# Two graph layers on one core: batches from stacked sums, earlier index loads, places loaded once a turn

## The diff under test

Layer 0's batches no longer transpose x on TensorE: sums and turned x stand above one another in `nodes0`, one VectorE copy takes both, and the projection multiplies with stacked weights `W_sum_x`, the bias coming by a matmul of its own. The residual rows are loaded one batch ahead. ScalarE makes all copies of A, B and AT, of which VectorE made a part. In layer 1 the index loads stand four groups behind in SyncE's loop over a ring of seven, so that the load for group u + 3 stands in the step of group u. The places of the sums' windows are prepared in `start_off` and loaded into seven registers once a turn. `picked_up` is a semaphore of its own for the picked tile, and the picks stand ahead of the waits for the gather and the add.

```diff
-ZERO_COLS = 790
+ZERO_COLS = 395
+IDX_BEHIND = 4
 ...
-            for u in range(RING):
-                sp.wait_ge(added[u], n_pass * TURNS + 1)
-            carry_wait(sp)
+            def load_idx(t, u, m):
+                sp.wait_ge(added[u], m)
+                sp.dma_start(idx[:, u, :], src_v(t, u)).then_inc(idx_in[u], 16)
+            for v in range(RING - IDX_BEHIND):
+                load_idx(0, v, n_pass * TURNS + 1)
 ...
                     for u in range(RING):
-                        sp.wait_ge(added[u], m)
-                        sp.dma_start(idx[:, u, :], src_v(t, u)).then_inc(idx_in[u], 16)
+                        v = (u - IDX_BEHIND) % RING
+                        if u < IDX_BEHIND:
+                            load_idx(t, v, m)
+                        else:
+                            load_idx(t + 1, v, m + 1)
 ...
             # ScalarE
+            def load_next_batch(dram, s):
+                act.reg_mov(next_batch, s + 1)
+                act.reg_alu(next_batch, next_batch, BATCHES - 1, op=ALU.min)
+                act.dma_start(x_b[:], batch_v(dram, act.snap(next_batch, min_val=0, max_val=BATCHES - 1))
+                              ).then_inc(res_in, 16)
 ...
             def batch0(s, c, m):
-                act.dma_start(x_b[:], batch_v(x, s)).then_inc(res_in, 16)
                 root(c)
 ...
+                load_next_batch(x, s)
                 act.wait_ge(AB_done, s + 1)
-                AB_ps, AB_rows = AB_part(0, BANK_ROWS)
-                act.activation(AB_rows, AB_ps, ACT.Copy).then_inc(AB_low_copied, 1)
-                act.wait_ge(AB_low_copied, s + 1)
-                act.wait_ge(AB_high_copied, s + 1)
+                AB_ps, AB_rows = AB_part(0, BLK)
+                act.activation(AB_rows, AB_ps, ACT.Copy).then_inc(AB_copied, 1)
+                act.wait_ge(AB_copied, s + 1)
                 act.dma_start(batch_v(A_dram, s), AB_b[:, 0]).then_inc(stored, 16)
                 act.dma_start(batch_v(B_dram, s), AB_b[:, 1]).then_inc(stored, 16)
+                for (AT_ps, first, end), done in zip(AT_parts, (AT_low_done, AT_high_done)):
+                    act.wait_ge(done, s + 1)
+                    carry_wait(act)
+                    ins = act.activation(cols_v(tables[1], s)[:, first:end, :],
+                                         AT_ps[0:D, 0:(end - first) * P].rearrange("k (c p) -> k c p", p=P), ACT.Copy)
+                ins.then_inc(AT_kept, 1)
 ...
             def batch1(s, c, m):
-                act.dma_start(x_b[:], batch_v(x1_dram, s)).then_inc(res_in, 16)
                 root(c)
                 act.wait_ge(norm_made, c + 1)
                 act.dma_start(batch_v(out, s), x1_b[:]).then_inc(stored, 16)
+                load_next_batch(x1_dram, s)
 ...
             # TensorE
-            def project(c, weights):
+            def project(layer, c):
+                rows, weights = ((2 * D, W_sum_x), (D + 1, W2_65))[layer]
                 pe.wait_ge(hT_made, c + 1)
+                if layer == 0:
+                    pe.matmul(z_ps[0][:, 0:BLK * D], ones[0:1, :], b_in[:].rearrange("o r d -> o (r d)"),
+                              start=True, stop=False)
                 for r in range(BLK):
-                    mm = pe.matmul(z_ps[0][:, r * D:(r + 1) * D], hT[:, r, :], weights[:], start=True, stop=True)
+                    mm = pe.matmul(z_ps[0][:, r * D:(r + 1) * D], hT[0:rows, r, :], weights[:],
+                                   start=layer == 1, stop=layer == 1 or r == BLK - 1)
 ...
             def batch0(s, c, m):
-                pe.wait_ge(res_in, s * 16 + 16)
-                for r in range(BLK):
-                    mm = pe.transpose(wide_ps[0][0:D, r * P:(r + 1) * P], x_b[:, r, :], ident[:])
-                mm.then_inc(x_turned, 1)
-                project(c, WT65)
+                project(0, c)
 ...
             # VectorE
+            def windows_of(layer, t):
+                starts = [dve.alloc_register(f"start{layer}_{u}") for u in range(RING)]
+                dve.load(starts, start_off[:, bass.ds(t, 1), 0:RING].rearrange("o t u -> o (t u)"))
+                return [(sum0, sum1)[layer].bitcast(U8)[
+                    :, bass.ds(dve.snap(start, donate=True, min_val=0, max_val=4 * N_PAD, out_of_modulus=4), 4 * WIN)
+                ].bitcast(F32) for start in starts]
-            def keep_sums(k, t, m, u, rows, sums):
-                start = window_start(dve, k, t, u)
+            def keep_sums(m, u, cols):
 ...
             def turn0(k, t, m, own):
+                cols = windows_of(0, t)
                 make_hot(t, m, 0)
                 for u in range(RING):
+                    pick_columns(dve, dve.tensor_copy, VEC_PICKED, 0, t, u)
                     dve.wait_ge(gathered[u], m * (16 * TILES))
                     dve.wait_ge(attr_up[u], m)
-                    add_up(u)
-                    pick_columns(dve, dve.tensor_copy, VEC_PICKED, 0, t, u)
+                    add_up(0, u, m)
 ...
             def batch0(s, c, m):
-                dve.wait_ge(x_turned, s + 1)
                 dve.wait_ge(sum_kept[RING - 1], m + 1)
-                dve.scalar_tensor_tensor(out=hT[0:D], in0=wide_ps[0][0:D, 0:BATCH].rearrange("k (c p) -> k c p", p=P),
-                                         scalar=one_eps[:, 0:1], in1=cols_v(sum0, s),
-                                         op0=ALU.mult, op1=ALU.add).then_inc(hT_made, 1)
+                dve.tensor_copy(hT[:], cols_v(nodes0, s)).then_inc(hT_made, 1)
                 residual_and_norm(0, c, s * 48 + 16)
-                dve.wait_ge(AB_done, s + 1)
-                AB_ps, AB_rows = AB_part(BANK_ROWS, BLK)
-                dve.tensor_copy(AB_rows, AB_ps).then_inc(AB_high_copied, 1)
-                dve.wait_ge(AT_done, s + 1)
-                dve.tensor_copy(cols_v(tables[1], s), wide_ps[1][0:D, 0:BATCH].rearrange("k (c p) -> k c p", p=P))
```

More of the change, by code:

```diff
@@ L33 @@
 LN_EPS = 1e-5
-ZERO_COLS = 790
+ZERO_COLS = 395
 STEPS = 5
 CHUNK = 16
[L38 to L43, removed]
+IDX_BEHIND = 4
+VEC_PICKED = ({3: (0, 0, 0, 1, 1, 1, 2, 2), 6: (2, 3, 3, 3, 4, 4, 5, 5)},
+              {3: (0, 0, 0, 1, 1, 1, 2, 2), 6: (2, 3, 3, 3, 4, 4, 5, 5)})
+ACT_PICKED = ({},
+              {})
+PICKED = tuple({**vec, **act} for vec, act in zip(VEC_PICKED, ACT_PICKED))
+SLOTS = {u: i for i, u in enumerate(sorted({*PICKED[0], *PICKED[1]}))}
+PICKS = len(SLOTS)
+assert all(v < u and len(steps) * CHUNK == P for picks in PICKED for u, steps in picks.items() for v in steps)
+assert set(PICKED[1]) <= set(PICKED[0]) and WIN + PICKS <= P and PICKS <= BLK and COLS >= TURNS * P
 assert HALF <= P and N < N_PAD and COLS % ZERO_COLS == 0 and TURNS < 2 ** STEPS and BATCHES <= WIN
@@ L80, in build @@
         zeros = sb("zeros", [P, ZERO_COLS])
-        W_in = sb("W_in", [D, D])
-        WT65 = sb("WT65", [D + 1, D])
+        W_in = sb("W_in", [D, 2, D])
+        W_sum_x = sb("W_sum_x", [2 * D, D])
+        b_in = sb("b_in", [1, BLK, D])
         W1AB = sb("W1AB", [D + 1, 2 * D])
         W2_65 = sb("W2_65", [D + 1, D])
-        eps_in = sb("eps_in", [D, 1])
-        one_eps = sb("one_eps", [D, 1])
+        eps_in = sb("eps_in", [2 * D, 1])
+        one_eps = sb("one_eps", [2 * D, 1])
         ln_eps = sb("ln_eps", [P, 1])
@@ L139, in build @@
         x_b = sb("x_b", [P, BLK, D])
-        hT = sb("hT", [D + 1, BLK, P])
+        hT = sb("hT", [2 * D, BLK, P])
         y = sb("y", [P, BLK, D])
@@ L148, in build @@
         AB_b = sb("AB_b", [P, 2, BLK, D])
+        pick_src = AB_b[0:TURNS].rearrange("t a r d -> t (a r d)")[:, 0:PICKS * P].rearrange(
+            "t (i e) -> t i e", e=P).bitcast(I32)
+        pick_bytes = x1T[0:TURNS, 0:PICKS, :].bitcast(I32)
         sum_ps = [ps(f"sum_ps{w}", 512) for w in range(2)]
@@ L188, in build @@
         attr_up = ring_sem("attr_up")
+        picked_up = ring_sem("picked_up")
         ew_in = ring_sem("ew_in")
@@ L212, in build @@
         AB_done = sem("AB_done")
-        AB_low_copied = sem("AB_low_copied")
-        AB_high_copied = sem("AB_high_copied")
-        AT_done = sem("AT_done")
+        AB_copied = sem("AB_copied")
+        AT_low_done = sem("AT_low_done")
+        AT_high_done = sem("AT_high_done")
+        AT_kept = sem("AT_kept")
         def edges(t, u):
@@ L236, in dst_cols, with tiles_gathered @@
             return hotT[0:WIN, u % 2].bitcast(I32)
-        def tiles_gathered(u):
-            return TILES - 1 if u in PICKED else TILES
+        def tiles_gathered(layer, u):
+            return TILES - 1 if u in PICKED[layer] else TILES
         def batch_v(dram, s):
@@ L267, in pick_columns @@
         def pick_columns(eng, copy, picked_here, layer, t, step):
-            for u, steps in picked_here.items():
+            for u, steps in picked_here[layer].items():
                 for c, at in enumerate(steps):
@@ L274, in pick_columns @@
                     places = [eng.alloc_register(f"place{layer}_{u}_{e}") for e in edges_of]
```

(111 more changed lines are left out.)

45 lines of the change are left out of this document (23 added, 22 removed).

## What the kernel has to compute

```python
def layer0(x, src, dst, edge_attr, W, b, eps):
    msg = relu(x[src] + edge_attr)
    agg = segment_sum(msg, dst, num_segments=12500)
    return relu(((1.0 + eps) * x + agg) @ W.T + b)

def layer1(h, e, src, dst, W1, b1, W2, b2):
    z = concatenate([h[src], h[dst], e], axis=1)
    return segment_sum(relu(z @ W1 + b1) @ W2 + b2, dst, num_segments=12500)

x = layernorm(x + layer0(x, src, dst, edge_attr_64, W, b, eps))
x = layernorm(x + layer1(x, edge_weight1, src, dst, W1, b1, W2, b2))
```

## Where the time went without the edit

| What | Value |
|---|---|
| Median of 3 runs | 3879.11 us (3878.89 to 3879.5) |
| Profiled execution: its time, its span | 3874.11 us, 3872.1 us |
| Busy: POOL, PE, DVE, ACT | 2848.9, 2287.6, 1894.5, 831.9 us |
| Share of the span: POOL, PE, DVE, ACT | 74%, 59%, 49%, 21% |
| Gathers of layer 0, of layer 1 (L388) | 1508 of 945 ns, 1508 of 944 ns |
| Single column copies of the picks (L282) | 14336 of 149 ns |
| Lift of edge terms by TensorE (L553) | 392 of 931 ns |
| ScalarE's copy of four of a batch's seven rows of A and B (L476), last batch | 0.60 us |

### Its profile

How to read it: one execution, slowest core, us unless ns; L and a number is a source line. 1 busy time by engine, 2 the same in 40 slices (tenths; PEclk the granted TensorE clock), 3 DMA queues, 4 the chain that set the end, 5 groups by cost and what they waited for, 6 DMA issues and landing times.

```text
span 3872.1 us, 60343 instructions
## 1 busy us (share of the span) xinstructions
PE 2287.6 (59%) x10985; PEld 1901.0 (49%) x10986; DVE 1894.5 (49%) x16369; ACT 831.9 (21%) x942; POOL 2848.9 (74%) x3024
## 2 busy tenths in 40 slices
PE   3555565565555565555566656755765665666566
PEld 2333343343333343334365655655755665666565
DVE  6444545454455545455444444544544444444454
ACT  2101011111111011111132322323332332332332
POOL 7777777777777777777477777777777777777775
PEclk7665666666666666666655655555555555555565
DMA  4222222222222222222122222222322232222222
GB/s 117 59 60 58 60 64 61 59 62 64 61 62 59 61 64 60 61 61 64 41 71 71 80 66 73 74 69 71 79 71 75 69 82 70 72 77 65 74 81 56
DMA packets 239045, 261.64 MB, mean 68 GB/s; under 512 B 135121, under 2 KB 145985, under 8 KB 238665
## 3 DMA queue, kind: packets, MB, share of 16 engines
q1 hardware_dynamic: 128968, 135.74, 11.8%
q0 software_dynamic: 96512, 99.02, 11.7%
q10 hardware_dynamic: 13250, 24.27, 2.1%
HBM read 245.87 MB, written 12.90 MB: 67 GB/s over the span
## 4 chain that ended last, share of the span: by engine, by line
POOL 52%; issue 23%; DVE 8%; PE 5%; DVEq 5%; DMA 3%; ACT 2%; POOLq 0%; ACTq 0%; SPq 0%
POOL gat L388 52%; DVE turned L282 5%; DVEq L275 2%; PE z_ps L616 2%; PE z_ps L543 1%; DMA gat<-A_dram,idx 1%; DVEq L280 1%; PE sum_ps L536 1%; DMA idx<-in_src 1%; DVE x_b L750 1%; DVE hT L835 1%; ACT L489 1%; ACT attr L489 1%; ACT attr L492 1%; DVEq L260 1%
## 5 line engine op out<-in xcount | busy, mean ns | idle before, releaser
L388 POOL DMA_INDIRECT gat<-A_dram,idx x1508 | 1422.9, 944 | 534.3 <-issue 484.6
L388 POOL DMA_INDIRECT gat<-in_x,idx x1508 | 1425.1, 945 | 465.2 <-issue 459.3
L536 PE MATMUL sum_ps<-hot,msg 128*64 128x96 f32 (+1 forms) x6272 | 1058.5, 359 | 1067.5 <-ACT msg L452 1060.8
L536 PEld LDWEIGHTS sum_ps<-hot,msg 128*64 128x64 f32 (+1 forms) x6272 | 950.2, 219 | 1254.0 <-ACT msg L452 1245.4
L282 DVE COPY turned<-nodes 64x1 f32 x14336 | 971.2, 149 | 871.3 <-issue 867.4
L616 PE MATMUL z_ps<-B_win,attr 97*128 97x64 f32 x3136 | 635.5, 390 | 191.7 <-ACT attr L492 190.5
L616 PEld LDWEIGHTS z_ps<-B_win,attr 97*128 97x128 f32 x3136 | 619.1, 303 | 208.9 <-issue 196.6
L452 ACT ACTIVATE msg<-gat 128x512 f32<-128x512 f32 x392 | 246.6, 629 | 2192.2 <-DVE gat L757 1411.8
L708 DVE TENSOR_TENSOR hot<-dst_rel,wide_ps 128x768 f32<-128x768 f32 x392 | 370.9, 952 | 206.3 <-issue 199.9
L757 DVE TENSOR_TENSOR gat<-z_ps,gat 128x512 f32<-128x512 f32 x392 | 259.8, 663 | 279.8 <-DMA gat<-A_dram,idx 135.0
L553 PE MATMUL z_ps<-attr,ident 128*128 128x512 f32 (+1 forms) x392 | 322.5, 931 | 19.8 <-issue 19.2
(11 more groups left out here) (80 smaller groups left out, 694.5 us busy)
## 6 DMA issues: line engine op xcount, KB each, us to landing
attr<-in_dst_row SPq DMA_DIRECT2D x196, 384.0 KB
attr<-in_ea SPq DMA_DIRECT2D x196, 256.0 KB, 2.7
gat<-in_x,idx POOLq DMA_INDIRECT x1508
gat<-A_dram,idx POOLq DMA_INDIRECT x1508
idx<-in_src SPq DMA_DIRECT2D x392, 4.0 KB
B_win<-B_dram SPq DMA_DIRECT2D x196, 24.0 KB
nodes<-in_xT ACTq DMA_DIRECT2D x1, 3136.0 KB, 20.6
x_b<-in_x ACTq DMA_DIRECT2D x14, 224.0 KB, 2.8
```

The costliest lines, as they stand in the source:

```text
L388: pool.indirect_dma_start(out=gat[:, u, j * D:(j + 1) * D], out_offset=None, in_=table[:, :], in_offset=bass.IndirectOffsetOnAxis(ap=idx[: ...
L536: mm = pe.matmul(sum_ps[u % 2][0:rows, 0:WIN], msg[:, u, j, 0:rows], hot[:, u, j, :], start=(j == 0), stop=(j == TILES - 1))
```

## Forecast, written ahead of the run

GpSimd's issuing of gathers was taken as the bound, 3767 of 3872 us. From 3879.1, index loads -36, layer step -3.5 and -3, tail -2 gave 3834.6, say 3834 us, range 3822 to 3850.

## Measured

The kernel now needs 1.2% less time.

The changed kernel takes 3832.85 us (3830.0 to 3835.27) against 3879.0 us of the kernel before: 0.9884 of it, 95% interval 0.987 to 0.9898. The profiled execution has a span of 3828.2 us against 3872.1, so 43.9 us went; by the medians it is 46.2.

What follows compares the result with a forecast made beforehand.

Steps and rivals of the forecast that it cites:

- the 105 us outside it: Span of 3872 us less 3767 of gathers and gaps: start 7.6, layer step 36.9, index-load waits, tail about 23.
- Index loads: GpSimd's waits for layer 1's index loads: 38 us lost; loads three groups earlier should remove nearly all, -36 us.
- Step between the layers: From layer 0 to layer 1: -3.5 us for load, transposes and what is given back, -3 for VectorE's lag.
- the load of x and the transposes: Between the layers: load of x (2.45 us) and seven transposes (1.69) leave the chain, about -4.8 with hand-overs.
- VectorE's lag: Between the layers: VectorE some 5 us behind the last gather; sums' places loaded once a turn give -3 us.
- Given back by bias matmul and longer copy: Between the layers: the bias matmul and ScalarE's longer copy of A and B cost about 1.3 us.
- Tail: Behind the last gather: picks moved ahead of the gather wait give -3 us, a useless last prefetch costs about 1.
- The way to the other side: Without index waits VectorE and TensorE lag until gathers wait for ring slots: 4 us a batch, about 3895 us; slower 0.04.

## Review

### Why the prediction held as a sum, and which of its steps did not

The main cause, shown: layer 1's index loads stood in SyncE's order behind waits for TensorE, and GpSimd, whose gathers pace the kernel, waited for them. It issues 3016 gathers of 0.944 us (median) with gaps of 0.305 us in every kernel measured here. With the loads moved by four groups and nothing else, the kernel before took 3837.67 us instead of 3877.33; with all else changed and the loads left in place, 3871.7. So 38 us (layer 1 in the profiles, 1919.3 to 1881.3) to 40 us (medians) of the 46 are the loads' place.

- *The forecast* was 3834 us, 3822 to 3850; measured were 3832.85. It took the gathers' issue as the bound and looked only at the 105 us outside it. That held: GpSimd's busy time is 2848.9 us before and 2847.6 after. That the sum came so near is in part luck: by the profiles layer 1 gave 1.9 us more than forecast and layer 0, at which nothing was put, 1.4, while the step between the layers gave 0.8 less and the tail 2.7 less. The Trainium skill (DMA: Bandwidth & Descriptors, "SWDGE vs HWDGE vs iDMA") says of a DMA that GpSimd issues that a core of GpSimd computes its descriptors in software; the trace agrees in so far as a gather kept GpSimd busy for the same 0.944 us (median) in both layers, before and after.
- *Index loads, forecast -36 us*: layer 1 from first to last gather went from 1919.3 to 1881.4 us, -37.9. The expectation that three groups ahead is ample held too: one group was already enough, 3830.84 us, where the longest wait in layer 1 had been 4.0 us. The Trainium skill (DMA: Bandwidth & Descriptors, "Anatomy of one DMA — SWDGE (gpsimd) path") says that any wait on a semaphore happens on the issuing sequencer before dispatch; the trace agrees: in the kernel before an index load went out at 2092.67 us, only behind two loads of the group before that had waited for TensorE, and GpSimd was idle for 2.90 us until it had landed.
- *Step between the layers, forecast -6.5 us*: measured -5.7 in the profiled execution and -4.4 in three kernels that kept this part of the change (the index loads put back, the loads one group ahead, the last load left out). The forecast was made up of -4.8 for the load of x and the transposes, -3 for VectorE's lag and +1.3 given back. The sum came near, but its largest term failed. The load of x (2.45 us) and TensorE's seven transposes (1.69 us) stood on the chain of waits, and their removal was put at -4.8. It gave next to nothing there. The kernel before, between the last add of layer 0 and the copy into hT, which the projection reads:

```profile
1901.09 0.61 DVE L757 TENSOR_TENSOR gat<-z_ps,gat 128x448 f32<-128x448 f32 x1
...
1902.54 2.82 PE L536 MATMUL sum_ps<-hot,msg 128*64 128x96 f32 x16 [2.04 <-ACT msg L452]
...
1903.65 0.36 ACTq L466 DMA_DIRECT2D x_b<-in_x  x1
...
1905.51 0.25 DVE L724 TENSOR_TENSOR nodes<-sum_ps,nodes 64x96 f32 x1 [3.12 <-PE sum_ps L536]
...
1906.23 1.67 PE L580 MATMUL wide_ps<-ident,x_b 128*64 128x128 f32 x7 [0.87 <-DMA x_b<-in_x]
...
1908.09 1.80 DVE L780 SCALAR_TENSOR_TENSOR hT<-wide_ps,one_eps,nodes 64x896 f32<-64x896 f32 x1 [2.33 <-PE wide_ps L580]
```

From last add to hT are 7.0 us. The same stretch of the changed kernel with its index loads put back, where load and transposes are gone and TensorE's last sums took the same 2.8 us:

```profile
1893.56 0.62 DVE L828 TENSOR_TENSOR gat<-z_ps,gat 128x448 f32<-128x448 f32 x1 [3.28 <-PE z_ps L620]
...
1898.10 0.25 DVE L792 TENSOR_TENSOR nodes<-sum_ps,nodes 64x96 f32 x1 [3.63 <-PE sum_ps L588]
1900.61 1.76 DVE L852 COPY hT<-nodes 128x896 f32 x1 [2.25 <-issue]
```

Again 7.0 us. Load and transposes ran beside TensorE's last sums, VectorE's last window and some 2 us in which VectorE waited for nothing that the profile shows; they came last by little, so the chain named them, and the path beside them was nearly as long. How little is seen in VectorE's idle time just before the copy into hT, 14 batches each: in layer 0 before (L780), in layer 1 before, where there are no transposes (L835), and in layer 0 of the changed kernel (L852):

```profile
DVE hT L780 <- PE wide_ps L580: 37.1, 14, 3.0
...
DVE hT L835 <- issue: 26.8, 14, 1.9
...
DVE hT L852 <- issue: 31.5, 14, 2.3
```

In the last batch it was 2.33 us, against 1.9 in layer 1: load and transposes held it up by some 0.4 us, and the changed kernel stands there 2.25 us without them.

- *VectorE's lag there, forecast -3 us*: the last add came 10.1 us behind the start of the last gather (1901.09 - 1891.02) and comes 3.6 us behind it (1893.61 - 1889.96), -6.4 us. This carried the step. The forecast put all of it down to the places of the sums' windows; they are a part: with them loaded for each group again, the add came 6.1 us behind and the step was 2.3 us longer. The picks' place, of which the forecast expected nothing here, gave 1.4 us, as the last two adds stand 5.0 us apart instead of 6.4. It does not do it by itself: moved alone in the kernel before, it made that step 61.4 us and the kernel 0.23% slower. The rest fits VectorE's batches. Over the 14 batches of layer 0 its waits for A and B (87.0 us) and AT (38.4) went, that for the transposed x (37.1) gave way to 31.5 us in the same place, and that for the projection rose from 48.4 to 74.0, some 105 us less in all; that part was not tried alone and stays argued.
- *Given back by bias matmul and longer copy, forecast +1.3 us*: from hT to the first gather of layer 1 are 20.8 us before and 22.8 after, +2.0. The bias matmul took 1.83 us, more than the whole 1.3 forecast for both, and ScalarE's copy 0.92 instead of 0.60.
- *Tail, from the last gather to the end, forecast -2 us (-3 for the picks, +1 for a useless last load)*: measured +0.7. The picks left the stretch between the last two adds, but the last add then waited 4.14 us for the lift of its picked tile, behind TensorE's sums of the group before; from last gather to last add are 4.9 us before and 3.7 after, -1.2 instead of -3. From the last add to the issue of the last store it became 0.65 us longer. The useless last load of residual rows cost 1.3 us, about as thought: with it left out, the last store was issued 2.4 us before the end instead of 3.7, and the tail was 23.4 us instead of 24.6.
- *The way to the other side*, that VectorE and TensorE would fall behind without the index waits as a brake, did not come: VectorE's waits for layer 1's gathers rose from 135.0 to 337.1 us, and with the index loads alone moved they were 116.0 us, with no gather waiting for a free buffer. But the danger seen in the picks' place was real: with the picks alone moved VectorE fell behind in layer 0, and two gathers did wait for a free buffer (3.0 us). The time named for this way, 3895 us, does not follow from its price: 4 us for each of 14 batches more than was saved are 56 us on top of the 3879 before, 3935.

### What to carry to other kernels

Look at which loads stand behind which waits in the order of the engine that issues them: a load that only feeds the pacing engine should not stand behind waits for the others, and one step of the loop ahead can be enough. A piece on the chain of waits is worth only the time by which it came last; before counting its duration as a gain, read in the timeline what ran beside it. Work moved out of a gap between two dependent steps may have been filling that gap for free.

### What the runs showed of the hardware that was not expected

The last group's sixteen matmuls of layer 0 took 1.53 us in the profiled execution of the changed kernel and 2.82 us in the same code with the index loads put back. The granted clock of that stretch was 1.00 in the one and 0.53 in the other, the upper and about the lower of TensorE's two levels (2.4 and 1.2 GHz). This explains the 1.3 us between their steps from layer to layer of 32.2 and 33.5 us. In both kernels TensorE had done the same just before: sixteen matmuls of 2.82 us in all, the lift of 0.69 us, and 1.61 us idle. In the 2 us ahead of the stretch the granted clock was already 0.87 in the one and 0.50 in the other; why it rose in one alone stays open.

A few of the first gathers are slow, up to 2.21 us before and 1.40 us in the changed kernel, where nearly all later ones take 0.944. With the index loads alone moved, or the picks alone, the slowest is 2.21 us again, and with the places loaded for each group it stays at 1.40, so it belongs to another part of the change; which, stays open.
